# One turn of an attention and mixture-of-experts kernel: ScalarE's copies of a turned block and of weight halves, and one low half of VectorE, in other places of the program

## The edit

In turn 0, ScalarE's copy of block 1's turned input and its high half are made in tile 4, after that tile's SiLU, and no longer in tile 5; `keys` stays in tile 5. The high half of weight part 6 is made in tile 8 (before: tile 9), that of part 7 in tile 9 (before: tile 11). VectorE's low half of part 6 stays in tile 10, but comes after `hidden` of tile 10 and `low` of tile 9, and no longer ahead of both. Nothing is added or removed.

```diff
-HIGH_AT = {3: 3, 5: 4, 7: 5, 9: 6, 11: 7, 13: 8}
+HIGH_AT = {3: 3, 5: 4, 7: 5, 8: 6, 9: 7, 13: 8}
 LOW_AT = {3: 2, 4: 3, 6: 4, 8: 5, 10: 6, 12: 7, 14: 8}
+
+LOW_LAST = 10
@@ ScalarE, turn
                         norm2(1, 2, BB)
-                    if j == 5 and by_tensor(t + 1):
+                    if j == 4 and by_tensor(t + 1):
                         turned_x2(t + 1)
                         x2_high(t + 1, nxt)
+                    if j == 5 and by_tensor(t + 1):
                         keys(KEYS_AHEAD, x0)
@@ VectorE, turn
                         actor_low()
-                    if isinstance(t, int) and t == 0 and j in LOW_AT:
+                    if isinstance(t, int) and t == 0 and j in LOW_AT and j != LOW_LAST:
                         weight_low(LOW_AT[j])
                     if is_tile(TILES * t + j):
                         hidden(t, j)
@@
                             low(t, j - 1)
                         else:
                             low(t - 1, TILES - 1)
+                    if isinstance(t, int) and t == 0 and j == LOW_LAST:
+                        weight_low(LOW_AT[j])
```

## The program it belongs to

```python
def reference(x, ctx, Wq, bq, Wk, bk, Wv, bv, router_w, actor_w1, actor_b1, actor_w2, actor_b2,
              gate_w, up_w, down_w):
    # cross attention, with a residual
    h = layernorm(x)
    q, k, v = h @ Wq.T + bq, ctx @ Wk.T + bk, ctx @ Wv.T + bv
    x = x + softmax(q @ k.T / sqrt(128)) @ v
    # experts: a router orders them, an actor says how many count
    h = layernorm(x)
    probs = softmax(h @ router_w.T)
    logits = clip(gelu(h @ actor_w1.T + actor_b1) @ actor_w2.T + actor_b2, -30, 30)
    count = argmax(logits) + 1
    scores = where(rank(probs) < count, probs, 0)
    out = 0
    for e in range(8):
        y = (silu(h @ gate_w[e].T) * (h @ up_w[e].T)) @ down_w[e].T
        out = out + scores[..., e:e + 1] * y
    return x + out
```

## Baseline

| | before |
|---|---|
| median of 3 runs | 769.77 us |
| time of the profiled execution | 769.73 us |
| its span in the profile | 767.8 us |
| TensorE (PE) matmul busy | 753.3 us, 98% |
| VectorE (DVE) busy | 620.0 us, 81% |
| ScalarE (ACT) busy | 566.3 us, 74% |
| GpSimd (POOL) busy | 574.1 us, 75% |
| granted TensorE clock | 1.0 |

### One profiled run, no edit

How to read it: one execution, slowest core, us unless ns; L and a number is a source line. 1 busy time by engine, 2 the same in 40 slices (tenths; PEclk the granted TensorE clock), 3 DMA queues, 4 the chain that set the end, 5 groups by cost and what they waited for, 6 DMA issues and landing times.

```text
span 767.8 us, 13807 instructions
## 1 busy us (share of the span) xinstructions
PE 753.3 (98%) x3771; PEld 375.5 (49%) x3771; DVE 620.0 (81%) x1365; ACT 566.3 (74%) x1002; POOL 574.1 (75%) x618
## 2 busy tenths in 40 slices
PE   8998999999999999999999999999999999999997
PEld 4544454444445445454544545445454544544443
DVE  6889788887878888787887978888787887878775
ACT  5988777777777776777767777776777767777654
POOL 2687978879696877969688696877969687686763
PEclk9999999999999999999999999999999999999999
DMA  9110201202030121202112030121202101010100
GB/s 345 49 34 15 48 22 35 50 14 56 15 83 15 41 57 27 55 14 67 27 26 64 5 81 14 41 54 26 55 14 67 29 15 29 1 41 1 29 1 27
DMA packets 58429, 32.44 MB, mean 42 GB/s; under 512 B 34960, under 2 KB 53520, under 8 KB 58384
## 3 DMA queue, kind: packets, MB, share of 16 engines
q1 hardware_dynamic: 58096, 31.43, 15.8%
q10 hardware_dynamic: 288, 0.48, 0.2%
HBM read 20.07 MB, written 4.22 MB: 32 GB/s over the span
## 4 chain that ended last, share of the span: by engine, by line
PE 83%; issue 5%; POOL 5%; DVE 3%; ACT 3%; DMA 1%; SPq 0%; POOLq 0%; DVEq 0%; ACTq 0%
PE bank L536 25%; PE bank L538 25%; PE bank L537 25%; POOL weighted L1072 3%; PE bank L424 2%; PE bank L446 1%; PE bank L435 1%; PE bank L532 1%; PE bank L519 1%; PE bank L491 1%; ACT silu L842 1%; DVE hid_lo L1390 1%; DVE bank L1384 1%; PE bank L510 1%; PE bank L504 1%
## 5 line engine op out<-in xcount | busy, mean ns | idle before, releaser
L1072 POOL TENSOR_TENSOR weighted<-silu,score_bc 128x512 f32<-128x512 f32 x336 | 428.3, 1285 | 136.3 <-ACT silu L842 131.4
L1384 DVE SCALAR_TENSOR_TENSOR bank<-bank,h_scale,weighted 128x512 f32<-128x512 f32 x336 | 252.8, 752 | 100.1 <-PE bank L538 85.9
L836 ACT ACTIVATE hid_hi<-bank 128x512 f16<-128x512 f32 x336 | 200.3, 596 | 154.2 <-DVE bank L1384 153.2
L842 ACT ACTIVATE silu<-bank,silu_scale 128x512 f32<-128x512 f32 x336 | 230.2, 685 | 22.1 <-PE bank L538 17.2
L1390 DVE TENSOR_TENSOR hid_lo<-bank,hid_hi 128x512 f16<-128x512 f32 x336 | 228.1, 679 | 13.4 <-ACT hid_hi L836 13.3
L536 PE MATMUL bank<-xn_lo,up_hi 128*128 128x512 f16 x336 | 127.4, 379 | 2.2 <-DVE hid_lo L1390 2.0
L536 PE MATMUL bank<-xn_lo,gate_hi 128*128 128x512 f16 x336 | 127.5, 380 | 1.3 <-ACT silu L842 1.3
L536 PE MATMUL bank<-hid_lo,down_hi 128*128 128x512 f16 x336 | 127.4, 379 | 0.5 <-DVE down_lo L1194 0.2
L537 PE MATMUL bank<-hid_hi,down_lo 128*128 128x512 f16 x336 | 127.3, 379 | 0.0
L538 PE MATMUL bank<-hid_hi,down_hi 128*128 128x512 f16 x336 | 127.3, 379 | 0.0
L538 PE MATMUL bank<-xn_hi,up_hi 128*128 128x512 f16 x336 | 127.3, 379 | 0.0
(11 more groups left out here) (186 smaller groups left out, 794.9 us busy)
## 6 DMA issues: line engine op xcount, KB each, us to landing
x_in<-in_x SPq DMA_DIRECT2D x16, 256.0 KB, 2.8
out<-out_sb SPq DMA_DIRECT2D x16, 256.0 KB, 2.4
xt_in<-in_x_t SPq DMA_DIRECT2D x14, 256.0 KB, 2.5
row_bc<-row_kept SPq DMA_DIRECT2D x14, 256.0 KB, 3.9
ctx_in<-in_ctx_t SPq DMA_DIRECT2D x14, 240.0 KB, 2.7
raw_gate<-in_gate_t SPq DMA_DIRECT2D x3, 448.0 KB, 6.2
raw_up<-in_up_t SPq DMA_DIRECT2D x3, 448.0 KB, 8.0
raw_down<-in_down_t SPq DMA_DIRECT2D x3, 448.0 KB, 9.9
```

Source lines behind the costliest of these rows:

```text
L836: af(hid_hi[j % HRING][:], up_bank[j % U_BANKS][:], ACT.Copy).then_inc(hid_hi_ready, 1)
L842: af(silu[j % RING][:], gate_bank[(par + j) % G_BANKS][:], ACT.Silu, scale=silu_scale[:])\
L1072: g.tensor_tensor(weighted[j % RING][:], silu[j % RING][:], score_bc[par][:], ALU.mult)\
L1384: v.scalar_tensor_tensor(up_bank[j % U_BANKS][:], up_bank[j % U_BANKS][:], h_scale[:], weighted[j % RING][:], ALU.mult, ALU.mult).then_inc ...
```

## Forecast, written ahead of the run

TensorE was taken to bound the kernel, its matmuls filling 98% of the span; turn 0's waits, 3.16 us at most, less 0.8 us for a new wait, gave a 2.3 us gain: 767.5 us, range 766.8 to 769.2.

## Timing with the edit

The kernel needs nearly the same time, 0.23% less.

The kernel after takes 768.43 us (median of 17 runs, 768.24 to 768.62); the kernel before, beside it, 769.97 us (17 runs, 769.73 to 770.88). The ratio is 0.9977, 95% interval 0.9970 to 0.9983, so the change gains 1.54 us. The profiled executions took 769.73 us before and 768.53 us after; their spans are 767.8 and 766.5 us. The two traces are therefore only 1.20 us apart: the profiled execution before is the shortest of its 17, the one after lies 0.10 us above its median.

The account below looks back on a forecast made before the run.

Parts of the forecast that it names:

- ScalarE's earlier copy and earlier high halves: Turn 0: the earlier copy ends TensorE's 0.89 us wait before the actor and router product; earlier high halves end later waits.
- VectorE comes out of part 4's low half about 1 us earlier: Turn 0: part 4's high half, for which VectorE idled 2.02 us, moves forward, so VectorE is about 1 us earlier.
- part 6's high half falls into idle time: ScalarE, before the high half of tile 8: it fits the 1.86 us idle time and is nearly free.
- TensorE's waits of 1.13 and 0.83 us go: Turn 0: tile 11 loses part 7's high half, VectorE no longer idles 1.47 us; 1.9 us counted of the two.
- four waits of TensorE: Turn 0, between 46 and 70 us: 0.89 + 0.31 + 1.13 + 0.83 = 3.16 us, the most that could be gained.
- the low half of part 6, now behind its tile, holds the gate product of tile 14: Turn 0: the 0.31 us wait goes, but a new wait before tile 14's gate product takes off 0.8 us.
- the gain isn't lost to VectorE: Turn 0: VectorE itself comes out about 1 us earlier, so it was claimed not to eat TensorE's gain.
- every later turn is bound by TensorE: Behind turn 0: TensorE sets the time in every turn, so the 2.3 us gain lasts to the end.
- The way to the slower side: Part 6's late low half costs its full 1.3 us and ScalarE delays hidden tiles 8 to 10: 770.6 us; no separate chance.

## Looking back

### Why the prediction was right, and where its sum was off

The change was forecast to gain 2.3 us, from the 769.77 us of three runs to 767.5 us, with a range of 766.8 to 769.2 us. It gained 1.54 us, from 769.97 to 768.43 us: the direction and the range held, the gain was 0.8 us smaller.

- **The main cause of the gain: ScalarE's earlier copy and earlier high halves.** The copy of block 1's input went ahead of a high half and a SiLU, TensorE no longer stood 0.89 us before the actor and router product, and that product starts at 46.27 us and not at 47.27. With the copy alone put back into its old place the kernel took 769.54 us, only 0.47 us below the one before: the copy is worth about 1 us. The high halves are worth the other half microsecond: moved alone they brought tile 16 of turn 0 0.54 us forward, the copy alone 0.96 us, the whole change 1.48 us.
- **The forecast that VectorE comes out of part 4's low half about 1 us earlier.** Right. It waited 0.88 us for part 4's high half and not 2.02, and ended that low half at 48.20 + 1.43 = 49.63 us and not at 49.39 + 1.37 = 50.76.
- **The forecast that part 6's high half falls into idle time, and that TensorE's waits of 1.13 and 0.83 us go.** Right: 0.94 us of ScalarE's idle time are still left, and of the two waits nothing is left. But the waits were undercounted. The forecast added up the listed idle times of four waits of TensorE, 0.89 + 0.31 + 1.13 + 0.83 = 3.16 us, and that time is counted from the listed end of a pipelined matmul. The one of 1.13 us is 1.51 us from start to start, where it is 0.22 us undisturbed, so it costs 1.29 us; counted in this way the four cost 3.72 us. With the new wait of 1.12 us (0.96 us listed) taken off, TensorE stood 69.45 - 66.80 = 2.65 us ahead at tile 14's up product, where the forecast had 2.3 us.
- **The forecast that the low half of part 6, now behind its tile, holds the gate product of tile 14.** Right: that product starts at 61.82 us and not at 61.70. The wait was put at 0.8 us without a working; from the forecast's own terms the low half ends at 61.51 + 0.3 us, TensorE comes to the product at 61.70 - 0.89 us, and the wait is 1.00 us. It measured 0.96 us. The move itself is worth nothing. With this low half put back ahead of its tile the kernel took 768.58 us against 768.43: the 0.96 us are gone, but the old wait of 0.31 us is back, and 0.21 us of the old one of 1.13 us for a SiLU. From tile 4's up product to block 2's attention product it was 68.21 - 44.03 = 24.18 us with the low half ahead and 68.10 - 43.81 = 24.29 us with it behind.
- **The step that missed: that the gain isn't lost to VectorE.** Nothing behind the removed waits was priced. VectorE, early now, reached the comparison of the router's scores before GpSimd had made their differences: it waited 0.79 us, and the comparison took 1.48 us and not 1.11. TensorE, waiting for the hidden tiles behind it, gave back 2.65 - 1.52 = 1.13 us before its up products of tiles 15 and 16, near the 0.79 + 0.37 = 1.16 us of the two. GpSimd made the differences only behind the weighing of tile 13, which waited 1.78 us for a SiLU. With the differences made one tile earlier, and nothing else, the kernel took 767.56 us, 0.87 us less, and tile 16 came 0.89 us sooner. So the new wait is the term that the forecast lacked. That the slower comparison costs the rest is argued and not shown: it took 1.47 us in that kernel too.
- **Why the sum was off by 0.8 us and not by more.** Up to tile 14's up product the forecast was about 0.3 us too low, behind it 1.1 us too high. That the two partly cancel is luck.
- **The forecast that every later turn is bound by TensorE, so that the gain lasts.** Right but for 0.3 us: 1.52 us at tile 16, 1.18 us at block 2's actor and router product, where TensorE waited 0.44 us for a transposed load, and 1.23 us at 687 us.
- **The way to the slower side** (the late low half in full, and hidden tiles 8 to 10 delayed by ScalarE's load) did not come: hidden tile 8's high half came 1.00 us sooner, at 56.19 us, with 0.94 us of idle time still before it.

### What to carry to other kernels

A wait that is removed in front of an engine that runs in program order brings it sooner to the next thing it needs from another engine; before counting the gain, go down its timeline and ask of each following instruction when its own inputs are ready, on every engine and not only on the one that was late. Here VectorE's removed wait was 1.47 us, and the slack behind it only the time between the end of the differences in the kernel before (68.22 + 0.61 = 68.83 us) and the comparison (69.22 us): 0.4 us. Take the cost of a wait from start to start, too, where matmuls are pipelined: the listed 1.13 us were 1.29. And judge one part of a small change by the place of a fixed product in the trace as well as by the median, since a single late load of 1.7 us hides a gain of 1 us.

### What the runs showed of the hardware

The comparison of the router's scores on VectorE (128x256, both inputs in SBUF) took 0.41 us when GpSimd was not weighing (69.24 us, between a weighing that ended at 67.83 + 1.35 = 69.18 us and one that began at 70.01 us), 1.11 us in the kernel before and 1.48 us in the kernel after, where it began 0.07 us behind a weighing (67.27 us, 2.68 us for two). There it ended at 68.82 us, about 0.2 us after the first of those two weighings must have (67.27 + 1.34 = 68.61, half of the two, an estimate). It goes the other way round too. In the kernel before, GpSimd's small product for the probabilities (128x32) started at 67.05 us, inside VectorE's low half of part 7, which has two inputs in SBUF and ended at 66.71 + 1.33 = 68.04 us; it took 1.09 us and ended at 68.14 us. In the kernel after it took 0.24 us, with no such instruction beside it. The Trainium skill, SBUF — State Buffer, section "Who interferes with whom", states that a VectorE instruction with two SBUF inputs contends with a GpSimd instruction that reads SBUF, and its section "SBUF: two separate sides" that whichever of the two starts first has the shared ports for its whole instruction. These rows agree with it in what is held and until when. One thing in them is left open: the comparison ended 0.2 us behind the weighing, and alone it takes 0.41 us.

Transposed loads landed 2.5 to 3.1 us after their issue in the stretch from 200 to 260 us of six traces. The load of the tokens' low half that is issued near 224 us took 2.7 to 3.1 us in these and 4.8 and 4.6 us in the two profiled executions that took 770.83 and 770.87 us; there TensorE waited 1.72 and 1.48 us for it, at 229 us. What makes such a load late stays open.
